# Regrouping the adapters' rows of A W: 16-row transfers from a copied bank in place of engine copies

**Trace summary.** The page is one execution under the profiler, slowest core; times in us unless marked ns, Lnnn a source line. Parts: engine busy times, 40 slices in busy tenths (PEclk is TensorE's granted clock), DMA queues, the critical chain, the costliest instruction groups (busy, mean ns, idle before and its releaser), DMA issues.

```text
span 167.3 us, 1815 instructions
## 1 busy us (share of the span) xinstructions
PE 160.1 (96%) x586; PEld 85.8 (51%) x586; DVE 86.4 (52%) x246; ACT 56.9 (34%) x108; POOL 5.6 (3%) x30
## 2 busy tenths in 40 slices
PE   5699999999999999999999999999999999989991
PEld 5245544643444444444444446464646464778880
DVE  0030015042665657575748483984454536599772
ACT  3000000193525251616160716175206473554400
POOL 4000000021010000000010000000000000000000
PEclk9999999999999999999999999999999999999999
DMA  4999999999999999999999996494030303009976
GB/s 106 329 428 415 423 423 421 421 419 425 421 417 429 415 423 419 421 417 427 417 423 421 417 382 270 141 413 198 0 129 0 125 0 125 0 8 406 391 325 251
DMA packets 9801, 52.05 MB, mean 311 GB/s; under 512 B 1344, under 2 KB 1856, under 8 KB 4928
## 3 DMA queue, kind: packets, MB, share of 16 engines
q1 hardware_dynamic: 8352, 47.71, 70.1%
q10 hardware_dynamic: 1440, 4.23, 6.7%
HBM read 43.55 MB, written 8.39 MB: 310 GB/s over the span
## 4 chain that ended last, share of the span: by engine, by line
PE 91%; DVE 3%; DMA 3%; issue 0%; ACT 0%; ACTq 0%; SPq 0%; DVEq 0%
PE ps_P L495 68%; PE ps_X L555 7%; PE ps_B L508 5%; PE ps_P L555 4%; DMA W_sb<-W_dram 3%; PE ps_B L555 2%; DVE M_sb L141 2%; PE ps_B L525 1%; PE ps_B L517 1%; PE ps_X L574 1%; PE ps_X L566 1%; DVE M_sb L136 1%; DVE x_keep L435 0%; ACT M_now L282 0%; ACTq L279 0%
## 5 line engine op out<-in xcount | busy, mean ns | idle before, releaser
L495 PE MATMUL ps_P<-W_sb,A_T 128*128 128x512 f32 x256 | 117.5, 608 | 1.6 <-DMA W_sb<-W_dram 1.6
L495 PEld LDWEIGHTS ps_P<-W_sb,A_T 128*128 128x128 f32 x256 | 48.3, 194 | 57.1 <-issue 56.3
L141 DVE COPY M_sb<-ps_P 16x512 f32<-16x512 f32 x32 | 22.0, 686 | 9.2 <-ACT M_sb L136 8.7
L136 DVE COPY M_sb<-ps_P 32x512 f32<-32x512 f32 x30 | 20.6, 686 | 10.6 <-PE ps_P L495 10.1
L136 ACT COPY M_sb<-ps_P 32x512 f32<-32x512 f32 x34 | 19.6, 577 | 14.8 <-PE ps_P L495 14.4
L141 ACT COPY M_sb<-ps_P 16x512 f32<-16x512 f32 x32 | 18.5, 577 | 4.7 <-DVE M_sb L136 4.3
L435 DVE TENSOR_TENSOR x_keep<-x_keep,ps_X 128x512 f32<-128x512 f32 x16 | 10.9, 687 | 16.4 <-PE ps_X L555 16.4
L555 PE MATMUL ps_X<-GT,M_now 128*128 128x256 f32 x64 | 15.2, 381 | 0.0
L380 DVE TENSOR_REDUCE Bx<-ps_B 128x48 f32<-128x192 f32 x8 | 2.9, 357 | 21.8 <-PE ps_B L517 21.8
L275 ACT COPY GT<-ps_B 128x256 f32<-128x256 f32 x8 | 3.0, 373 | 32.0 <-PE ps_B L525 32.0
L555 PEld LDWEIGHTS ps_X<-GT,M_now 128*128 128x128 f32 x64 | 12.0, 190 | 3.2 <-issue 1.8
(11 more groups left out here) (46 smaller groups left out, 59.0 us busy)
## 6 DMA issues: line engine op xcount, KB each, us to landing
W_sb<-W_dram SPq DMA_DIRECT2D x30, 1024.0 KB, 17.6
x_keep<-x_dram SPq DMA_DIRECT2D x8, 1024.0 KB, 22.3
out_dram<-x_keep ACTq DMA_DIRECT2D x8, 512.0 KB, 2.7
out_dram<-x_keep SPq DMA_DIRECT2D x7, 512.0 KB, 3.1
W_sb<-W_dram SPq DMA_DIRECT2D x3, 512.0 KB, 6.4
W_sb<-W_dram SPq DMA_DIRECT2D x2, 256.0 KB, 4.6
B_sb<-B_rows_dram SPq DMA_DIRECT2D x1, 512.0 KB, 11.7
BT_sb<-B_cols_dram SPq DMA_DIRECT2D x1, 512.0 KB, 12.5
```

The lines of the kernel that those rows point to most:

```text
L136: return copy(M_sb[Q * i:Q * i + Q, blk * NA + 2 * j + odd_adapter, :], ps_P[Q * j:Q * j + Q, n, :])
L141: return copy(M_sb[Q * i:Q * i + R, blk * NA + 2 * j + odd_adapter, :], ps_P[Q * j:Q * j + R, n, :])
L495: ins = nc.tensor.matmul(ps_P[:, n, :], A_T[step % 2][:, kk, :], W_sb[slot][:, k, :], start=(kk == 0), stop=(kk == K - 1))
```

**Starting point.**

| what | before |
|---|---|
| median of the timed runs | 168.59 us |
| the profiled execution: its time, its span | 169.23 us, 167.3 us |
| TensorE matmuls busy | 160.1 us (96%), granted clock 1.0 |
| VectorE busy, ScalarE busy | 86.4 us (52%), 56.9 us (34%) |
| the chain that ended last | TensorE 91%, VectorE 3%, DMA 3% |
| all that TensorE waited for | 1.6 us for W (the first), 1.6 us for `ident` at the start, 0.5 us for `M_now` |
| DMA while W and x stream (41.0 to 49.4 us) | share 1.01, 421 GB/s |
| W of step 10 (2 x 1 MB) | issued at 61.80 us, first used at 91.94 us |
| W loads, issue to landing | 4.4 us at least, 16.5 median, 22.9 at most |

**Reference program.**

```python
x = x + ffn(cond(x, A, B, adapter_ids))      # x: 8 x 256 x 1024, float32

def cond(x, A, B, ids):                      # A: 8 adapters x 1024 x 16, B: 8 x 16 x 1024
    Bx = einsum('bni,bri->bnr', x, B[ids])
    return einsum('bnr,bor->bno', Bx, A[ids])

def ffn(h, gate_w, expert_w):                # gate_w: 1024 x 8, expert_w: 8 x 1024 x 1024
    top_vals, top_idx = top_k(einsum('bsh,he->bse', h, gate_w), 2)
    w_e = einsum('bsk,bske->bse', softmax(top_vals), one_hot(top_idx, 8))
    return einsum('bseo,bse->bso', einsum('bsh,eho->bseo', h, expert_w), w_e)
```

**Change tried.** Every step uses the same A. One ScalarE copy takes the whole bank (128 x 512) to one of four SBUF buffers `P_rows`, and eight transfers of 16 rows (2 KB a row) then put each adapter's rows in place in `M_sb`. ScalarE's queue issues them; for the last step ScalarE's and SyncE's queues issue four each. The table of odd and even slots, the swapped A and all row copies of VectorE go.

```diff
+P_BUFFERS = 4
...
-        A_T = [sb(f"A_T{v}", [P, K, P]) for v in range(2)]
+        A_T = sb("A_T", [P, K, P])
...
+        P_rows = [sb(f"P_rows{n}", [P, N]) for n in range(P_BUFFERS)]
...
-        def whole(copy, pair, j, odd_adapter):
...
-        def first_half(copy, pair, j, odd_adapter):
...
+        def move_rows(engine, step, adapters):
+            blk, e = step // E, step % E
+            for a in adapters:
+                engine.dma_start(M_sb[e * R:(e + 1) * R, blk * NA + a, :],
+                                 P_rows[step % P_BUFFERS][a * R:(a + 1) * R, :]
+                                 ).then_inc(rows_moved[step % P_BUFFERS], DMA)
+
+        def wait_for_rows(engine, steps):
+            for n in range(P_BUFFERS):
+                moved = len(range(n, steps, P_BUFFERS))
+                engine.wait_ge(rows_moved[n], moved * NA * DMA)
...
+            sp.wait_ge(P_copied, STEPS)
+            move_rows(sp, STEPS - 1, range(NA // 2, NA))
...
-            def odd_adapters(pair, part):
...
+            def copy_rows(step):
+                act.wait_ge(W_used, 2 * step + 2)
+                if step >= P_BUFFERS:
+                    act.wait_ge(rows_moved[step % P_BUFFERS], step // P_BUFFERS * NA * DMA)
+                nc.scalar.copy(P_rows[step % P_BUFFERS][:], ps_P[:, step % BANKS, :]).then_inc(P_copied, 1)
+                act.wait_ge(P_copied, step + 1)
...
                 if b is not None:
                     copy_BxT(b)
-                odd_adapters_after(step - 1)
+                if step >= 1:
+                    copy_rows(step - 1)
+                    move_rows(act, step - 1, range(NA))
                 if b is not None:
                     exps(b)
                 v = final_after(step)
                 if v is not None:
                     if v == 0:
-                        act.wait_ge(odd_rows, E)
-                        act.wait_ge(even_rows, E)
+                        wait_for_rows(act, E)
                     stage_M(v)
...
+            copy_rows(STEPS - 1)
+            move_rows(act, STEPS - 1, range(NA // 2))
+            wait_for_rows(act, STEPS)
             for v in range(NB, 2 * NB):
                 stage_M(v)
...
-            swapped = A_T[1][:].rearrange("p k (j h r) -> p k j h r", h=2, r=R)
-            given = A_T[0][:].rearrange("p k (j h r) -> p k j h r", h=2, r=R)
-            for h in range(2):
-                nc.vector.tensor_copy(swapped[:, :, :, h, :], given[:, :, :, 1 - h, :]).then_inc(A_swapped, 1)
...
-                even_adapters_after(step - 1)
...
-                    ins = nc.tensor.matmul(ps_P[:, n, :], A_T[step % 2][:, kk, :], W_sb[slot][:, k, :],
+                    ins = nc.tensor.matmul(ps_P[:, n, :], A_T[:, kk, :], W_sb[slot][:, k, :],
...
-                if step == 1:
-                    pe.wait_ge(A_swapped, 2)
-                if step >= BANKS and step % 2 == 0:
-                    pe.wait_ge(odd_rows, step - 2)
-                    pe.wait_ge(even_rows, step - 2)
+                if step >= BANKS:
+                    pe.wait_ge(P_copied, step - BANKS + 1)
```

More of the change, by code:

```diff
@@ L36, in adaln_ffn @@
     HALF = K // 2
-    PAIRS = E // 2
     STEPS = BLOCKS * E
@@ L45, in adaln_ffn @@
     assert RG <= Q and C % QUADS == 0 and CF * S == N
-    assert NA * R == P and E * R == P and 2 * R == Q and NB == E and E == LANES8 and J == 2 and BLOCKS == 2
+    assert NA * R == P and E * R == P and NB == E and E == LANES8 and J == 2 and BLOCKS == 2
     with ExitStack() as ctx:
@@ L58, in adaln_ffn @@
         ids_sb = sb("ids_sb", [P, NB], I32)
-        odd_i = sb("odd_i", [P, NB], I32)
-        odd_f = sb("odd_f", [P, NB])
         ident = sb("ident", [P, P])
         count_up = sb("count_up", [P, R])
-        other = sb("other", [P, E])
         own = sb("own", [P, NA])
         AG_own = sb("AG_own", [P, NA, E])
-        slot_expert = sb("slot_expert", [P, NB, E])
-        A_T = [sb(f"A_T{v}", [P, K, P]) for v in range(2)]
+        A_T = sb("A_T", [P, K, P])
         B_sb = sb("B_sb", [P, D])
@@ L108, in adaln_ffn @@
         consts_made = sem("consts_made")
-        A_swapped = sem("A_swapped")
         tables = sem("tables")
@@ L123, in adaln_ffn @@
         W_used = sem("W_used")
-        odd_rows = sem("odd_rows")
-        even_rows = sem("even_rows")
-        last_wholes = [sem(f"last_wholes{side}") for side in range(2)]
+        P_copied = sem("P_copied")
+        rows_moved = [sem(f"rows_moved{n}") for n in range(P_BUFFERS)]
         F_done = sem("F_done")
@@ L131, in adaln_ffn @@
         block = ctx.enter_context(nc.Block())
-        def whole(copy, pair, j, odd_adapter):
-            blk, i = pair // PAIRS, pair % PAIRS
-            n = (2 * pair + (0 if odd_adapter else 1)) % BANKS
-            return copy(M_sb[Q * i:Q * i + Q, blk * NA + 2 * j + odd_adapter, :], ps_P[Q * j:Q * j + Q, n, :])
-        def first_half(copy, pair, j, odd_adapter):
-            blk, i = pair // PAIRS, pair % PAIRS
-            n = (2 * pair + (1 if odd_adapter else 0)) % BANKS
-            return copy(M_sb[Q * i:Q * i + R, blk * NA + 2 * j + odd_adapter, :], ps_P[Q * j:Q * j + R, n, :])
+        def move_rows(engine, step, adapters):
[8 more added lines that the diff above has]
+                engine.wait_ge(rows_moved[n], moved * NA * DMA)
         def F_banks(v):
@@ L175, in load_A_part @@
                 begin, end = A_PARTS[n]
-                sp.dma_start(A_T[0][:, begin:end, :], A_dram[:, begin:end, :]).then_inc(A_landed[n], DMA)
+                sp.dma_start(A_T[:, begin:end, :], A_dram[:, begin:end, :]).then_inc(A_landed[n], DMA)
             load_A_part(0)
@@ L219, in _ @@
                            allow_small_or_imprecise_dtypes=True).then_inc(consts_made, 1)
-            for half, value in enumerate((1.0, -1.0)):
-                nc.gpsimd.memset(other[:].rearrange("p (i h) -> p i h", h=2)[:, :, half], value).then_inc(consts_made, 1)
             nc.gpsimd.memset(own[:], 1.0).then_inc(own_steps, 1)
@@ L305, in _ @@
                     copy_GT(b)
[L307 to L311, removed]
             for v in range(EARLY, NB):
@@ L341, in table_step @@
                 ins.then_inc(tables, 1)
-            for n in range(len(A_PARTS)):
-                dve.wait_ge(A_landed[n], DMA)
-            swapped = A_T[1][:].rearrange("p k (j h r) -> p k j h r", h=2, r=R)
-            given = A_T[0][:].rearrange("p k (j h r) -> p k j h r", h=2, r=R)
-            for h in range(2):
-                nc.vector.tensor_copy(swapped[:, :, :, h, :], given[:, :, :, 1 - h, :]).then_inc(A_swapped, 1)
[L350 to L360, removed]
+            dve.wait_ge(consts_made, 2)
             dve.wait_ge(own_steps, 3)
@@ L364, in _ @@
                                               own[:].unsqueeze(2).to_broadcast([P, NA, E]), ALU.mult))
-            dve.wait_ge(tables, 5)
+            dve.wait_ge(tables, 1)
             def route(b):
@@ L393, in route @@
                 step(nc.vector.tensor_tensor(hot_jk,
-                                             slot_expert[:, b, :].unsqueeze(1).to_broadcast([P, J * TOP, E]),
+                                             count_up[:, 0:E].unsqueeze(1).to_broadcast([P, J * TOP, E]),
                                              top_nof[:].rearrange("p j k -> p (j k)").unsqueeze(2)
@@ L414, in route @@
                 assert n[0] == ROUTE_OPS
[L416 to L428, removed]
             def add_bank(v, g):
@@ L535, in final @@
                 if v == EARLY + 2:
-                    pe.wait_ge(odd_rows, STEPS - 2)
-                    pe.wait_ge(even_rows, STEPS - 2)
+                    pe.wait_ge(P_copied, STEPS - 2)
                 elif v == EARLY + 3:
-                    pe.wait_ge(odd_rows, STEPS)
-                    pe.wait_ge(even_rows, STEPS)
+                    pe.wait_ge(P_copied, STEPS)
                 for g in range(FB):
@@ L565, in gate_product @@
                 for k in range(K):
-                    last = nc.tensor.matmul(ps_X[0][:, 0:E], A_T[0][:, k, :], gate_sb[:, k, :],
+                    last = nc.tensor.matmul(ps_X[0][:, 0:E], A_T[:, k, :], gate_sb[:, k, :],
                                             start=(k == 0), stop=(k == K - 1))
@@ L571, in BG_product @@
                 pe.wait_ge(B_landed, DMA)
-                pe.wait_ge(tables, 5)
+                pe.wait_ge(tables, 1)
                 for c in range(C):
```

**Predicted.** The prediction took TensorE to bound the kernel nearly everywhere. Its terms for a middle step, the transfers and the end summed as 168.59 + 0 + 0 + 0.2 = 168.8 us, range 168.1 to 170.6.

**After the run.** Change in run time: +11.1%.

| | before | after |
|---|---|---|
| median of the timed runs | 168.53 us | 187.17 us |
| ratio, 95% interval | | 1.111 (1.1067 to 1.1153) |
| the profiled execution: its time, its span | 169.23, 167.3 us | 187.03, 184.3 us |
| TensorE busy, ScalarE busy | 160.1, 56.9 us | 164.2, 27.7 us |

What follows compares the result with a forecast made beforehand.

Steps and rivals of the forecast that it cites:

- TensorE bounds the kernel, and the removed copies give back nothing: Whole trace: TensorE busy 160.1 of 167.3 us, waits run through it on 91%; removed copies return only what it waits for.
- The prediction's list of TensorE's waits: Whole trace: TensorE waits 1.6 us for the first weights and 0.46 us for M at the end.
- An issue costs 0.34 us, so the exponential comes 1.2 us late and 1.1 us of slack remain: Mid-kernel step: one copy and eight issues take 3.6 us, G slips about 0.8, some 1.1 us stay free; cost 0.
- The rival that the prediction named: Small transfers issue at 0.55 us or share full DMA engines badly; half a us in eight steps, 172.5 us; slower: 0.26.
- the sum: Whole kernel: 168.59 + 0 + 0 + 0.2 = 168.8 us.
- a middle step: Step with ScalarE's copies from 49.96 us: exponential moves from 52.45 to about 53.6, G to about 55.4; cost 0.
- The transfers add 0.6 us of DMA work a step, which the backlog takes: Each step: 0.26 MB on top of 3.15 MB of W and x, 0.6 us at 421 GB/s; cost 0, less certain.
- The end costs 0 to 0.3 us: After the last bank's copy: rows land at 148.3 to 148.6, TensorE resumes at 149.7 to 150.0 us; cost 0 to 0.3.

**Why the prediction was wrong.**

The kernel went from 168.5 to 187.2 us, where 168.8 had been forecast and at most 170.6. The main cause: cutting the regrouping into 128 transfers of 16 neighbouring rows sets two limits that lie side by side. The first alone makes nearly all of the loss (186.0 us); with most of the first lifted, the second still holds the kernel at 186.5 us.

1. *ScalarE's queue.* An issue of a row transfer takes 0.61 us, and with the gap eight hold the queue for 5.1 us a step, ahead of the copy of BxT and the exponential, on both of which TensorE's next routing products hang. With the rows spread over other partitions, so that the DMA stream was hardly slowed, and this order kept, the kernel still took 186.0 us.
2. *The DMA stream.* With ScalarE's work put ahead of its issues and the same transfers, it took 186.5 us, and TensorE waited 11.3 us for W. Taking the 16 rows of a transfer from every eighth partition instead of 16 neighbouring ones then gave 173.8 us, so the slow stream was 12.7 us of that loss; the rest is what the issues on ScalarE's queue still cost. One transfer of 128 rows in place of eight lifts both and gave 168.45 us, the time of the kernel before.

Point by point:

- **TensorE bounds the kernel, and the removed copies give back nothing.** Right: VectorE's busy time fell by 42 us and ScalarE's by 29, and neither is seen in the time. (The prediction's list of TensorE's waits left out 1.6 us for `ident`, which is there before and after.)
- **An issue costs 0.34 us, so the exponential comes 1.2 us late and 1.1 us of slack remain.** This step failed, by its price. It was taken from stores of 512 KB over 128 partitions; the first loads of W in the same trace took 0.43 us in the median, and no issue in it had the shape of the new ones. The row transfers took 0.61 us, whether the rows were 2 KB or 32 bytes. The exponential came 3.05 us late, TensorE waited up to 1.1 us for G, and six of the later steps lost 0.8 to 1.3 us each, 5.9 together. The chain of waits was right: with 5.1 us of issues the same working has the exponential 2 us later than forecast, and about 0.9 us a step lost. The rival that the prediction named had this mechanism (0.55 us an issue, half a us in each of eight steps), but priced it at 172.5 us (168.59 + 8 x 0.5 is 172.6), and had no first steps in it.
- **The first steps, which the sum left out.** This failed too. It priced a middle step and the end. ScalarE waits for the product BG, which the routing needs, until 32.8 us; three steps' rows are due then, and 24 issues stand ahead of the first copy of BxT. TensorE stood still for 8.1 us and went on at the 1.2 GHz level: 10.9 us, the largest term.
- **The transfers add 0.6 us of DMA work a step, which the backlog takes.** This failed as well: they take 2.7 us a step from the stream. The rival named small transfers that share the full DMA engines badly, without a price of its own. The packets of the kernel after from 40 to 56 us, by queue (q1 is SyncE's, with W and x; q10 is ScalarE's, with the rows; packets, MB, share):

```profile
q1 hardware_dynamic: 572, 4.17, 88.3%
q10 hardware_dynamic: 570, 0.59, 14.7%
```

4.17 MB in 16 us are 261 GB/s for W and x, 62% of 421, so 6.1 us of the stream are gone; 0.59 MB are 18 transfers of 32.8 KB, and each takes 0.34 us from the stream. A step's 3.15 MB then need 7.5 + 8 x 0.34 = 10.2 us, and a step of TensorE takes 8.5. With ScalarE's work ahead of its issues the steps took 10.5 us in the mean (seven from 38.9 to 112.1 us). In the kernel after this did not show as a wait: ScalarE's queue had stretched the steps to 9.3 to 9.8 us, and W went on landing while TensorE stood still for 8.1.
- **The end costs 0 to 0.3 us.** Too low: TensorE waited 1.06 us for M and not 0.46, 0.6 us more, again by the slower issues; the last landing took 2.05 us, less than the 2.4 assumed.

How much the place of the rows matters follows from the same arithmetic on three layouts of 32 KB. With the rows spread over every eighth partition and ScalarE's order as the change made it, the same 16 us have:

```profile
q1 hardware_dynamic: 726, 5.29, 88.7%
q10 hardware_dynamic: 694, 0.70, 13.4%
```

That is 331 GB/s for W and x beside 21 transfers, or 0.16 us each. In one transfer over all 128 partitions the rate was 424 GB/s in all, which is 0.56 us for the 256 KB of a step, or 0.07 us per 32 KB. So 16 neighbouring rows cost about twice what rows on every eighth partition cost, and those about twice what rows over all 128 cost. The Trainium skill, in *SBUF — State Buffer*, section "Door 1: The DMA port swizzle", says that DMA bandwidth depends on how many of SBUF's 16 DMA ports a transfer's partitions reach, four neighbouring partitions sharing one. By that map 16 neighbours reach 4 ports, every eighth partition 8, and all 128 partitions 16; as an estimate from its 435 GB/s that is 0.30, 0.15 and 0.075 us for 32 KB. The measured 0.16 and 0.07 us agree, and the measured 0.34 us is an eighth more; from 40 to 98 us the same working gives 0.35 us in this kernel and 0.37 us in the one with ScalarE's work ahead of its issues. The runs show that the place of the rows is what costs; that it is the port is the page's account, which they fit in the main but do not see.

The Trainium skill's *DMA: Bandwidth & Descriptors*, section "Issuing engines are not separate DMA queues", says that issuing takes time on the sequencer "which is usually small relative to the DMA itself". A row transfer took 1.9 to 11.6 us from issue to landing here, so against one transfer the 0.61 us is indeed the smaller. But transfers overlap and the issues of one queue do not: eight issues hold ScalarE for 5.1 us, while the eight transfers take 2.7 us from the stream.

One remainder is open in part. With ScalarE's work ahead of its issues and the rows spread, or cut to 32 bytes, 173.8 and 173.1 us were left, some 5 us above the kernel before. With spread rows the profiled execution took 172.5 us. Its span, 170.0 us, is 3.7 above the median span of the kernel before (166.3), and its trace accounts for that: 3.5 us are waits for M, whose staging on ScalarE stands behind the issues, and 0.4 us the longer wait at the end. The other executions of that kernel took 173.0 us at a mean granted clock of 0.999, and 174.6 and 175.2 us at 0.990; where that clock was lost, no trace shows.

**What to carry to other kernels.**

Price a small transfer by a transfer of its own shape: its issue does not shrink with its bytes, and an engine that issues it does nothing else meanwhile, so ask what stands behind the issues, in the first steps as well as in a middle one. Where the DMA engines are full, look at which partitions a transfer touches and not at its bytes alone: on 16 neighbouring ones it cost the stream about five times what the same bytes cost over 128. And when the chain names one limit, lift it in an experiment before you trust its size, for here the next limit lay within a us of it (187.2 and 186.5 us).

**What had not been expected of the hardware.**

- An issue of a transfer of 16 rows, SBUF to SBUF, took 0.61 us in the median on ScalarE's and SyncE's queues alike, for 2 KB and for 32 bytes a row, for neighbouring and for spread partitions, with full and with idle DMA engines. One of 128 rows took 0.47 us, a store of 512 KB 0.34. Why fewer rows take longer stays open.
- The same 128 transfers of 32 KB left the DMA engines at 323 to 331 GB/s or at 393 to 394 GB/s from 60 to 100 us, by their partitions alone. The busy share of the engines was 1.02 to 1.03 at either rate, and 1.01 at 421 GB/s before the change: a full share does not show the loss, only the rate does.
- While TensorE stood still for 8.1 us, its granted clock fell (0.56 from 45 to 50 us), and afterwards it was 0.52, the lower of its two levels, from 50 to 56 us and 1.00 from 56 to 62.
